# A four-layer graph network: list maxima merged beside the last pool chunks, a unit matrix built on VectorE, and a trimmed half strip

## The edit

Five things are changed. (1) `merge` and `rest_tile` of all but the last few tiles of a pool layer (6 in layer 0, 2 in the others) move out of the tail: one tile a chunk, from chunk `fix_at + 7` on. The masking of missing values in the last layer becomes an operation of its own (`settle`) and stays in the tail. (2) `ident_b` is made on VectorE, from a scan that counts columns and a small DMA that turns one row into a column, and no longer by ScalarE from GpSimd's `ident`. (3) In the last strip the second half strip has 248 columns and not 320, in 300 float32r products in all. (4) The first aggregation has eight groups of source tiles and not six. (5) The input x and the fills of the list are loaded behind two zeroed tiles of the matrix and not five, some semaphores are joined, and the branches of GpSimd's `If` are exchanged.

```diff
+LAST_PIECE = -(-(N - (NG - 1) * GC - PIECE) // 8) * 8
-GROUPS0 = [range(0, 5), range(5, 10), range(10, 15), range(15, 20), range(20, 23), range(23, NT)]
+GROUPS0 = [range(0, 5), range(5, 10), range(10, 14), range(14, 18), range(18, 21), range(21, 23), range(23, 24), range(24, NT)]
...
-        AHEAD = GT
+        AHEAD = 2
...
+        def merge_at(l):
+            return fix_at(l) + 6
+        def merged_by(l, i):
+            return max(0, min(NT, i - merge_at(l) - 1))
...
+            sp.wait_ge(counted, 1)
+            sp.dma_start(own_no[:, :], count[0:1, :], allow_slow_non_contiguous=True
+                         ).then_inc(own_no_in, 16)
...
+            v.wait_ge(pool_const, 1)
+            v.tensor_tensor_scan(count[:, :], ones[:, :], ones[:, :], 0.0, ALU.mult, ALU.add).then_inc(counted, 1)
...
+            v.wait_ge(own_no_in, 16)
+            v.tensor_scalar(ident_b[:, :], count[:, :], own_no[:, 0:1], None, ALU.is_equal).then_inc(ident_ready, 1)
...
-            act.wait_ge(pool_const, 2)
-            act.activation(ident_b[:, :], ident[:, :], ACT.Copy).then_inc(ident_ready, 1)
...
+            def merge(l, t):
+                run = acc[:, :, t * P:(t + 1) * P]
+                v.wait_ge(rt_ready, l * NT + t + 1)
+                v.tensor_tensor(run, halves(bank[6 + t % 2][:, 0:D]), run, ALU.max).then_inc(merged, 1)
...
             for l in range(LAYERS3):
                 for i in range(NCHUNK):
+                    if merged_by(l, i):
+                        v.wait_ge(merged, l * NT + merged_by(l, i))
                     chunk(l, i)
+                    for t in range(merged_by(l, i), merged_by(l, i + 1)):
+                        v.wait_ge(chunk_free, l * NCHUNK + i + 1)
+                        merge(l, t)
...
-                def merge(t):
+                def settle(t):
                     run = acc[:, :, t * P:(t + 1) * P]
-                    v.wait_ge(rt_ready, l * NT + t + 1)
-                    both = v.tensor_tensor(run, halves(bank[6 + t % 2][:, 0:D]), run, ALU.max)
-                    if l == 2:
-                        link(both)
-                        both = v.scalar_tensor_tensor(out=run, in0=run, scalar=-1e30, in1=run, op0=ALU.is_gt, op1=ALU.mult)
-                    both.then_inc(merged, 1)
+                    v.wait_ge(merged, l * NT + t + 1)
+                    v.scalar_tensor_tensor(out=run, in0=run, scalar=-1e30, in1=run, op0=ALU.is_gt, op1=ALU.mult).then_inc(settled, 1)
...
-                    if t < NT:
-                        merge(t)
+                    if merged_by(l, NCHUNK) <= t < NT:
+                        merge(l, t)
+                    if l == 2 and t < NT:
+                        settle(t)
...
+                        ends = [PIECE, min(GC, PIECE + LAST_PIECE) if c == NG - 1 else GC]
+                        a_hi = [hi_ring[:, j, o * PIECE:ends[o]] for o in range(2)]
+                        a_lo = [lo_ring[:, j, o * PIECE:ends[o]] for o in range(2)]
+                        width = [end - o * PIECE for o, end in enumerate(ends)]
...
-                                pe.matmul(bank[2 * f + o][:, 0:PIECE], x_hi, a_hi[o], start=first, stop=False)
+                                pe.matmul(bank[2 * f + o][:, 0:width[o]], x_hi, a_hi[o], start=first, stop=False)
...
                     pick_chunk(l, i)
...
+                    for t in range(merged_by(l, i + 1), merged_by(l, i + 2)):
+                        rest_tile(l, t)
```

## The program it belongs to

```python
edge_index = jnp.stack([src, dst])
x = _layernorm(x + _L0_gnn_ref(x, edge_index, edge_weight, W, b))      # A^T-like sum of x @ W, by the transposed edges
x = _layernorm(x + _L1_gnn_ref(x, src, dst, edge_weight, W, b))        # relu([x, A x] @ W + b)
x = _layernorm(x + _L2_gnn_ref(x, src, dst, edge_weight, ...))         # (1+eps) x + A x, two dense layers with batch norm
x = _layernorm(x + _L3_gnn_ref(x, src, dst, ...))                      # three max-pool layers

def _pool_max(h, edge_src, edge_dst):
    pooled = jax.ops.segment_max(h[edge_src], edge_dst, num_segments=N)
    cnt = jax.ops.segment_sum(jnp.ones((edge_dst.shape[0],), h.dtype), edge_dst, num_segments=N)
    return jnp.where((cnt > 0)[:, None], pooled, 0)
# layer 3: h1 = relu(x Wp + bp); x = relu([x, pool(h1)] Wm1); x = LN(relu([x, pool(x)] Wm2) + x); x = LN(relu([x, pool(x)] Wm3) + x)
```

## Where the time went without the edit

| | before |
|---|---|
| median of 3 runs | 2328.08 us |
| profiled execution, its own time | 2325.77 us |
| span of its profile | 2323.9 us |
| TensorE matmul busy | 1826.9 us, 79% |
| VectorE busy | 1367.8 us, 59% |
| GpSimd busy | 1302.5 us, 56% |
| ScalarE busy | 580.7 us, 25% |
| first and last scatter into the matrix (start) | 50.7 and 546.2 us |
| float32r products of the two aggregations (start) | 605.7 to 1185.2 us |

### One profiled run, no edit

How to read it: one execution, slowest core, us unless ns; L and a number is a source line. 1 busy time by engine, 2 the same in 40 slices (tenths; PEclk the granted TensorE clock), 3 DMA queues, 4 the chain that set the end, 5 groups by cost and what they waited for, 6 DMA issues and landing times. The chain is left out here.

```text
span 2323.9 us, 30180 instructions
## 1 busy us (share of the span) xinstructions
PE 1826.9 (79%) x9970; PEld 1385.6 (60%) x9970; DVE 1367.8 (59%) x2502; ACT 580.7 (25%) x1196; POOL 1302.5 (56%) x1300
## 2 busy tenths in 40 slices
PE   3329465499789998899977778878999898898894
PEld 3218354388789997888865545435765346564363
DVE  7992010012744555533355367999378996579995
ACT  0100000000354453455544423222311002211015
POOL 2777777777776777777100135672545723456631
PEclk8759687799899999999988889999999999999997
DMA  8774213134355553555531356896567853667722
GB/s 339 304 281 148 85 57 114 49 122 142 103 159 145 146 147 98 138 146 141 149 115 32 115 207 251 286 326 231 180 213 248 274 199 103 203 224 264 267 63 71
DMA packets 173342, 400.01 MB, mean 172 GB/s; under 512 B 46165, under 2 KB 80006, under 8 KB 169750
## 3 DMA queue, kind: packets, MB, share of 16 engines
q1 hardware_dynamic: 124358, 333.20, 42.9%
q0 software_dynamic: 48848, 65.06, 9.9%
HBM read 268.92 MB, written 129.21 MB: 171 GB/s over the span
## 5 line engine op out<-in xcount | busy, mean ns | idle before, releaser
L1889 PE MATMUL bank<-o_ring,h_parts 126*128 126x392 bf16 x3600 | 653.8, 333 | 87.0 <-DVE XA L1265 53.0
L742 POOL DMA_INDIRECT rings<-pool_in,list_src x408 | 405.9, 995 | 423.3 <-DVE rings L1277 208.1
L1889 PEld LDWEIGHTS bank<-o_ring,h_parts 126*128 126x128 bf16 x3600 | 339.4, 98 | 378.5 <-DVE XA L1265 125.2
L716 POOL DMA_INDIRECT places_and_list<-il_val,il_idx x392 | 429.2, 1095 | 135.8 <-issue 133.0
L1265 DVE TENSOR_TENSOR XA<-bank,XA 128x784 f32<-128x784 f32 x456 | 435.5, 966 | 64.2 <-PE bank L1889 63.8
L657 POOL DMA_INDIRECT adjacency<-total,place_i x392 | 377.4, 963 | 131.8 <-issue 117.6
L1042 DVE TENSOR_TENSOR lo_ring<-a_ring,hi_ring 128x640 fp32r<-128x640 f32 x250 | 204.3, 826 | 265.7 <-ACT x_hi_ring L1468 261.0
L1749 PE MATMUL bank<-hi_ring,x_hi_ring 128*128 128x320 f32 x1000 | 234.2, 316 | 26.8 <-DVE lo_ring L1042 18.2
L1462 ACT ACTIVATE hi_ring<-a_ring 128x640 fp32r<-128x640 f32 x250 | 184.3, 737 | 228.9 <-DMA a_ring<-adjacency 199.7
L1751 PE MATMUL bank<-lo_ring,x_hi_ring 128*128 128x320 f32 x1000 | 231.7, 313 | 0.0
L1753 PE MATMUL bank<-hi_ring,x_lo 128*128 128x320 f32 x1000 | 231.2, 313 | 0.0
(11 more groups left out here) (273 smaller groups left out, 1910.8 us busy)
## 6 DMA issues: line engine op xcount, KB each, us to landing
a_ring<-adjacency SPq DMA_DIRECT2D x315, 320.0 KB
running_max<-rings SPq DMA_DIRECT2D x102, 512.0 KB, 3.8
adjacency<-AT SPq DMA_DIRECT2D x25, 1600.0 KB, 5.5
o_ring<-picks SPq DMA_DIRECT2D x50, 784.0 KB, 6.3
o_ring<-places SPq DMA_DIRECT2D x25, 784.0 KB, 7.6
picks<-o_ring SPq DMA_DIRECT2D x25, 784.0 KB, 6.0
a_ring_b<-adjacency SPq DMA_DIRECT2D x60, 320.0 KB, 4.9
h_rows<-pool_in SPq DMA_DIRECT2D x75, 125.0 KB
```

The lines of the kernel that those rows point to most:

```text
L716: pool.indirect_dma_start(out=IL, out_offset=bass.IndirectOffsetOnAxis(ap=il_idx[:, t:t + 1], axis=0), in_=il_val[:, t:t + 1], in_offset=N ...
L742: pool.indirect_dma_start(out=g_ring[:, u, :], out_offset=None, in_=H[l], in_offset=bass.IndirectOffsetOnAxis(ap=list_src[:, t:t + 1], axis=0)
L1889: last = pe.matmul(out[o], h_parts[0:ROWS, m % H_SLOTS, part, f * P:(f + 1) * P], o_ring[0:ROWS, m % O_SLOTS, cols[o]], start=part == 0 an ...
```

## On the chip

Run time went up by 0.65%.

The kernel became slower: 2343.61 us, median of 6 runs (2339.87 to 2344.75), against 2327.56 us for the kernel before, also of 6 runs. The ratio is 1.0065, with a 95% interval of 1.0052 to 1.0077: a small loss, 0.65%, but clear of the noise. The forecast was 2302 us.

What follows compares the result with a forecast made beforehand. Four stages, each with its own limit: GpSimd scatters behind the ranks, VectorE's normalization, TensorE in the aggregations, VectorE in the last chunks. Gains 8 + 3 + 9 + 7 = 27 us, about 2301; predicted 2302 us, range 2286 to 2323.

Steps and rivals of the forecast that it cites:

- the start: Start of the kernel: unit matrix built on VectorE by about 7 us, so ranks and GpSimd scatters come about 8 us earlier.
- the end of the first aggregation: First aggregation: one source tile fewer behind the last blocks, the last group's first strip ready sooner; 3 us gained.
- the trimmed half strip: Aggregations, paced by TensorE: 72 columns less in 300 products, at 0.42 ns a column, gives 9 us.
- the moved merges: Pool layers: merges beside the last chunks cost less than the tails give back; net 7 us gained.
- The price of a merge: Last chunks of pool layers, VectorE full: about 0.37 us a merge, 8 us a layer for 23, 7 in layer 0.
- a stall on the gathers: Merges after the fix row: named among smaller losses that would only bring the gain down; no size given.
- The gain in the tails: Pool-layer tails: some 16 us in the last layer (five tiles from 13.58 to near 10), layer 1 about 10, layer 0 5.
- The strongest rival: 248-column float32r products fall to the plain float32 rate: 300 cost near 80 us, time about 2390 us; chance one in six.

## Afterwards

### Why the prediction was wrong

The prediction was 2302 us, 27 us gained: 8 at the start, 3 at the end of the first aggregation, 9 by the trimmed half strip and 7 by the moved merges. (By its own terms the last is 31 less 23, so 8, and the sum 2300; this changes nothing.) The kernel took 2343.6 us, 16 us more than before. The direction failed on one term, the moved merges: forecast to gain 7 us, they lost about 37. The other three parts together gained 22 us where 20 were forecast.

**The main cause.** Joining 65 tiles of the list beside the last chunks, and not in the tails, costs 49.5 us in the chunks and gives 11.6 back in the tails. With the merges put back in the tail and everything else of the change kept, the kernel took 2307.0 us, 36.6 less, and its chunk stretches had their old lengths of 24 to 27 us a layer.

**The price of a merge was too low.** The prediction said that the last chunks keep VectorE full and took 0.37 us for a merge, a figure that none of its rows shows; the operation lasts 0.42 us. A chunk with a merge took 1.54 us against 0.99, so 0.55 more. Over 65 merges that is 35 us where the prediction had 23. What it left out is TensorE, which was just as full (busy for all of the last 27.00 us of chunks of the last layer before the change) and got the turns (its transposes of the gathered tiles), 0.25 us each; and the waits that come with a merge. The program lets VectorE finish the chunk before the merge and the merge before the next chunk, and TensorE's turns alternate with its products over two banks. With the merges started six chunks later the price was again 0.54 us each. How much of it the waits make up is read from the rows; no run leaves them out.

**The wait for the gather was named and not priced.** The prediction called a stall on the gathers behind the fix row a small loss. The chain from the fix row, the last write into the list before its rows can be gathered, is that write by GpSimd, its landing, a gather and its landing; in layer 1 the write began at 1882.6 us and the first turn at 1890.9 us, 8.3 us later, while TensorE finished the products of the chunks ahead of it at 1886.5 us. A turn that waits in TensorE's order holds up the chunks: 3.6, 4.4 and 1.5 us idle, and slower products behind (granted clock 0.58 over 6.6 us in layer 1). It cost about 14 us over the three layers, what is left of the 49.5 us when 65 merges at 0.54 are taken off. With the start six chunks later the wait was gone and the kernel took 2323.3 us, 20 us less with 18 fewer moved merges.

**The gain in the tails was too high.** The prediction had 5, 10 and 16 us; measured were 4.0, 7.4 and 3.0, and 2.8 of the 7.4 came also with the merges left in the tail. A tile without its turn and merge takes 1.29 us on TensorE where it took 1.51, and that came, in all of layer 0 and in the first ten tiles of the others. The 16 us of the last layer rested on a five-tile period of 13.6 us falling to 10. It fell to 12.46 us once, and otherwise stayed at 13.65 and 13.53 us. Two things kept it up. TensorE idles about 4 us in each period, before and after, beside VectorE's block of normalization for five tiles, during which no product bank is read. And the granted clock was 0.75 in the two long periods against 0.86 in the short one and 0.87 in the old ones; by these figures it took back the 1.1 us that the lighter tiles had gained. With the products freed from the masking that stands behind this block, TensorE still idled 3.2 to 3.5 us in each period, waiting for a bank, and the tail was 3 us shorter.

**The start was right for the ranks and left out the rest.** The prediction had ranks and scatters 8 us earlier, by the unit matrix. The unit matrix came 10 us earlier and the first ranks 7.3. But the first scatter came 12.7 us earlier, as it now follows the ranks by 0.3 us and not by 5.6. Before, GpSimd's first instruction behind the branch of its `If` came 5.2 us after the branch, just as the ranks were done, and the scatter 5.6 us behind it; now it comes 0.1 us after the branch, while the ranks are still being made. The exchange of the two branches, which the prediction gave nothing, is the likely cause, and no run has it alone. The smaller lead of zeroed tiles also got nothing and was needed: with the load of x put back behind five zeroed tiles the first scatter began at 43.7 us and not 38.0.

**The end of the first aggregation was right in size.** From the last scatter to the first float32r product the time fell from 59.5 to 55.7 us, 3.8 us against the 3 forecast. In the four other profiles with the eight groups it was 56 to 58 us, so 1.8 to 3.5 us less; no run takes the groups back alone.

**The trimmed half strip was right in kind and nearly in size.** A product of 248 columns starts the next one 34 ns sooner than one of 320, a little more than the 30 ns of the prediction. The two aggregations shrank from 579.5 to 573.0 us, 6.5 us where the prediction had 9 (300 products, 72 columns, 0.42 ns a column); in four other profiles of this trimming they took 572.0 to 576.6 us, so the gap to 9 is of the size of the scatter between runs. The strongest rival, that a 248-column float32r product falls to the plain float32 rate and costs some 80 us, is excluded: its duration was 270 ns against 303 for the wide one. The Trainium skill, "TensorE: Matmul & The Clock Gate", section "Back-to-back issue gap", says that in a stream the spacing is set by weight load and product together. In this trace the weight loads took 188 ns with either width and the spacing still fell from 147 to 113 ns, so here the weight load did not hold it up.

### What to carry to other kernels

Work moved beside a saturated stretch cost more here than its own length, as it has to wait for the stretch and the stretch for it: look at the busy time of every engine there, not of one, and price the work by the start-to-start times of dependent operations on both engines that alternate. A consumer put into an in-order queue holds up all that stands behind it, so the latency of its whole chain of supply has to be counted in items of that queue before its place is chosen. Before a tail is credited with a gain, ask which engine sets its period; removing work of another one shortens only the part of the tail that it paces. Compare such periods at equal granted clock, or a gain can hide behind a slower one.

### What the runs showed of the hardware that was not expected

- A 4.4 us pause of TensorE was paid twice: six products of 392 columns took 2.17 us for the next two chunks, against 1.16 us, at a granted clock of 0.58 over 6.6 us.
- Two unlinked VectorE operations of 128x784 float32 started 0.88 us apart (four in 3.61 us), and an operation that waits for such a one started 1.01 us after it, though each lasts 0.97.
- A float32r product of 248 columns kept the rate of the wider one: 113 ns from start to start against 147 ns at 320 columns.
- GpSimd's first instruction behind a compare-and-branch started 5.2 us after it in the kernel before, and 0.1 us after it where the two branches stand in the other order.
- Periods of five tiles in the last tail took 12.46 us at a granted clock of 0.86 and 13.65 us at 0.75, with nearly the same work on VectorE (8.5 and 8.6 us busy).
